# First transfers of a graph network kernel reordered over two queues, and its first bias products moved behind the edge products

## The edit

SyncE loads x in one transfer and then the first chunk in two halves by columns of the slot. ScalarE issues the identity, both index lists, the other constants, the first selector rows and the first bias rows; `eps` gets a tile of its own, set by VectorE. TensorE waits for the identity alone before its transposes, for each half chunk ahead of its three products, and runs the two bias products of the first projection behind the edge products.

```diff
--- before.py
+++ after.py
@@ -111,7 +111,7 @@
         ab = sb("ab", [P, 8])
         pooled, choice0 = rt[:, 80:86], rt[0:1, 56:60]
         lg8, top8 = rt[0:1, 8:16], rt[0:1, 16:24]
-        eps = con[:, K_EPS:K_EPS + 1]
+        eps = sb("eps", [P, 1])
 
         ident = con[:, K_ID:K_ID + P]
         iota = con[:, K_IOTA:K_IOTA + P]
@@ -137,19 +137,13 @@
 
         @block.sync
         def _(sp):
-            for h in range(2):
-                cols_h = slice(h * HALF, (h + 1) * HALF)
-                sp.dma_start(X[:, cols_h], x[:, cols_h]).then_inc(S(f"x{h}_loaded"), 16)
-            sp.dma_start(con[:, :], cst).then_inc(S("con_loaded"), 16)
+            sp.dma_start(X[:, :], x).then_inc(S("x_loaded"), 16)
 
             def load(slot, index):
                 sp.dma_start(ring[:, slot, :], chunks[index]).then_inc(S(f"slot{slot}"), 16)
 
-            load(0, 0)
-            sp.dma_start(sd_i[:, 0, :], src.rearrange("(p t) -> p t", t=ET)).then_inc(S("index_loaded"), 16)
-            sp.dma_start(sd_i[:, 1, :], dst.rearrange("(p t) -> p t", t=ET)).then_inc(S("index_loaded"), 16)
-            sp.dma_start(bsrc[:, 0:D], bias_rows[:, 0:D]).then_inc(S("bias_loaded"), 16)
-            sp.dma_start(selb[:, 0:P], sel[:, 0:P]).then_inc(S("sel0_loaded"), 16)
+            sp.dma_start(ring[:, 0, 0:CH // 2], chunks[0][:, 0:CH // 2]).then_inc(S("front0_loaded"), 16)
+            sp.dma_start(ring[:, 0, CH // 2:CH], chunks[0][:, CH // 2:CH]).then_inc(S("slot0"), 16)
             load(1, 1)
             sp.dma_start(edg, edge.rearrange("(p t) k -> p t k", t=ET)).then_inc(S("edge_loaded"), 16)
             sp.dma_start(we, w_edge.rearrange("p (k f) -> p k f", k=2)).then_inc(S("we_loaded"), 16)
@@ -233,14 +227,16 @@
             def ring_unit(c, turn, bank, lhsT, ks=WHOLE, **kw):
 
 
-                if ks.start == 0:
+                if c == 0:
+                    pe.wait_ge(S("slot0" if ks.start else "front0_loaded"), 16)
+                elif ks.start == 0:
                     pe.wait_ge(S(f"slot{c % SLOTS}"), 16 * (turn + 1))
                 last = unit(bank, lhsT, ring[:, c % SLOTS, :], ks=ks, **kw)
                 if ks.stop == KT:
                     last.then_inc(S("units_done"), 1)
 
 
-            pe.wait_ge(S("con_loaded"), 16)
+            pe.wait_ge(S("ident_loaded"), 16)
             for h in range(2):
                 pe.wait_ge(S("xn_ready"), h + 1)
                 transposes(tiles(xn, h), B[6 + h]).then_inc(S("xn_tr"), 1)
@@ -256,10 +252,6 @@
                 for t in range(ET):
                     last = mm(B[5][:, o:o + P], ohb[:, a, t, :], ohb[:, b, t, :], start=t == 0, stop=t == ET - 1)
             last.then_inc(S("adj_done"), 1)
-            pe.wait_ge(S("sel0_loaded"), 16)
-            pe.wait_ge(S("btab_ready"), 2)
-            for h in range(2):
-                bias(B[2 + h], B_BN, h, start=False, stop=True).then_inc(S("wn_done"), 1)
             pe.wait_ge(S("edge_loaded"), 16)
             pe.wait_ge(S("onehot32_ready"), 1)
             for k in range(2):
@@ -267,8 +259,13 @@
                     last = mm(B[4][:, k * P:(k + 1) * P], edg[:, t, k * P:(k + 1) * P], ohd32[:, t, :],
                               start=t == 0, stop=t == ET - 1)
             last.then_inc(S("eat_done"), 1)
+            pe.wait_ge(S("sel0_loaded"), 16)
+            pe.wait_ge(S("btab_ready"), 2)
+            for h in range(2):
+                bias(B[2 + h], B_BN, h, start=False, stop=True).then_inc(S("wn_done"), 1)
 
             pe.wait_ge(S("we_loaded"), 32)
+            pe.wait_ge(S("con_loaded"), 16)
             pe.wait_ge(S("b5_free"), 1)
 
             mm(B[5][0:1, 2 * P:3 * P], con[:, K_HALF:K_HALF + 1], apT[:, :], start=True, stop=True).then_inc(S("deg_done"), 1)
@@ -667,7 +664,7 @@
             def root(k):
 
                 act.wait_ge(S("var_ready"), k)
-                A(std[:, :], mv[:, 1:2], ACT.Sqrt, bias=eps).then_inc(S("std_ready"), 1)
+                A(std[:, :], mv[:, 1:2], ACT.Sqrt, bias=eps[:, :]).then_inc(S("std_ready"), 1)
 
             def save(out_ap, in_ap, name):
                 A(out_ap, in_ap, ACT.Copy).then_inc(S(name), 1)
@@ -679,10 +676,15 @@
                 return t[:, 3 * h:3 * h + 3, :].rearrange("p k n -> p (k n)")
 
 
-            act.wait_ge(S("first_set"), 1)
+            act.dma_start(con[:, 0:P], cst[:, 0:P]).then_inc(S("ident_loaded"), 16)
+            act.dma_start(sd_i[:, 1, :], dst.rearrange("(p t) -> p t", t=ET)).then_inc(S("index_loaded"), 16)
+            act.dma_start(sd_i[:, 0, :], src.rearrange("(p t) -> p t", t=ET)).then_inc(S("index_loaded"), 16)
+            act.wait_ge(S("first_set"), 2)
             A(std[:, :], mv[:, 1:2], ACT.Sqrt).then_inc(S("first_root"), 1)
-            act.wait_ge(S("con_loaded"), 16)
+            act.dma_start(con[:, P:N_CST], cst[:, P:N_CST]).then_inc(S("con_loaded"), 16)
+            act.dma_start(selb[:, 0:P], sel[:, 0:P]).then_inc(S("sel0_loaded"), 16)
             root(1)
+            act.dma_start(bsrc[:, 0:D], bias_rows[:, 0:D]).then_inc(S("bias_loaded"), 16)
             act.wait_ge(S("xn_tr"), 1)
             save(flat(xnT, 0), h3(B[6]), "xnT0_saved")
             act.wait_ge(S("onehot_dst_ready"), 1)
@@ -883,9 +885,10 @@
                 return V.tensor_scalar(o, i, mv[:, 0:1], rstd[:, 0:1], ALU.subtract, ALU.mult)
 
             V.memset(mv[:, :], 1.0).then_inc(S("first_set"), 1)
-
-            for h in range(2):
-                dve.wait_ge(S(f"x{h}_loaded"), 16)
+            V.memset(eps[:, :], EPS).then_inc(S("first_set"), 1)
+
+            dve.wait_ge(S("x_loaded"), 16)
+            for h in range(2):
                 stats(h, halves(X)[h])
             dve.wait_ge(S("first_root"), 1)
             spread_of(1)
```

## The program it belongs to

```python
edge_index = jnp.stack([src, dst])            # 2048 edges between 128 nodes
xn = _layernorm(x, axis=-1)                   # x is 128 x 768
x = x + _L0_gnn_ref(xn, edge_index, edge_attr_256, ...) + _L0_mix_ref(xn[None], ...)[0]
...
def _L0_gnn_ref(node_features, edge_index, edge_features, Wn, bn, We, be, ...):
    nodes = node_features @ Wn.T + bn         # the first projection
    edge_proj = edge_features @ We.T + be
    for l in range(3):
        msgs = nodes[src] + nodes[dst] + edge_proj
        agg = jax.ops.segment_sum(msgs, dst, num_segments=n)
        combined = jnp.concatenate([nodes, agg], axis=-1)
        h = relu(_layernorm(combined @ W1[l].T + b1[l], ln_g[l], ln_b[l]))
        nodes = h @ W2[l].T + b2[l] + nodes
    ...
```

## The kernel as it stood

| what | us |
|---|---|
| measured, median of 3 runs | 363.94 (363.13 to 365.5) |
| the profiled execution's span | 361.4 |
| TensorE busy | 337.8 (93%) |
| VectorE busy | 136.3 (38%) |
| ScalarE busy | 71.9 (20%) |
| transfers of ring chunks on the chain that ended last | 2% |
| TensorE's wait for the first ring chunk | 1.4 |

### One profiled run, no edit

One profiled execution on the slowest core, in us unless ns is written; L12 is line 12 of the kernel. 1 busy time (PEld: TensorE's weight loads), 2 busy tenths in 40 slices (PEclk: granted clock), 3 DMA queues, 4 the chain that ended last, 5 costly groups with the idle time before them and its releaser, 6 DMA issues.

```text
span 361.4 us, 3473 instructions
## 1 busy us (share of the span) xinstructions
PE 337.8 (93%) x1314; PEld 213.0 (59%) x1314; DVE 136.3 (38%) x255; ACT 71.9 (20%) x136; POOL 4.3 (1%) x9
## 2 busy tenths in 40 slices
PE   1999999999999999999996999999984999999796
PEld 1587656665665565567764555656643566575373
DVE  2840204102320325814404389999015131051323
ACT  2200002000100012213111435522201212124311
POOL 0000000000000001000000100000000000000000
PEclk9999999999999999999998799999996999999899
DMA  8999998868785877777994699997783061000001
GB/s 253 402 364 333 423 414 311 276 247 277 266 327 208 324 276 279 269 264 295 378 453 175 253 424 424 422 353 281 292 304 124 2 215 46 0 0 2 0 0 44
DMA packets 11702, 90.37 MB, mean 250 GB/s; under 512 B 1797, under 2 KB 2309, under 8 KB 2858
## 3 DMA queue, kind: packets, MB, share of 16 engines
q1 hardware_dynamic: 11690, 90.21, 66.6%
HBM read 89.81 MB, written 0.39 MB: 250 GB/s over the span
## 4 chain that ended last, share of the span: by engine, by line
PE 91%; DVE 4%; DMA 2%; issue 1%; ACT 1%; SPq 0%; ACTq 0%; DVEq 0%
PE B L229 68%; PE B L209 4%; PE B L618 3%; PE B L463 2%; DMA ring<-in_chunks 2%; PE B L267 2%; PE B L222 2%; PE B L295 1%; PE B L279 1%; PE B L629 1%; DVE st L871 1%; PE B L282 1%; PE B L217 1%; DVE nodes L883 1%; PE B L257 0%
## 5 line engine op out<-in xcount | busy, mean ns | idle before, releaser
L229 PE MATMUL B<-ring,nodT 128*128 128x384 f32 x288 | 96.5, 486 | 0.0
L229 PEld LDWEIGHTS B<-ring,nodT 128*128 128x128 f32 x288 | 53.7, 190 | 35.0 <-issue 2.3
L229 PE MATMUL B<-ring,zh 128*128 128x384 f32 x144 | 47.6, 486 | 0.0
L229 PEld LDWEIGHTS B<-ring,zh 128*128 128x128 f32 x144 | 26.9, 190 | 17.4
L229 PE MATMUL B<-ring,xnt 128*128 128x384 f32 x96 | 35.3, 518 | 1.4 <-DMA ring<-in_chunks 1.4
L871 DVE BATCH_NORM_STATS2 st<-B 128x6 f32<-128x384 f32 x12 | 6.8, 566 | 70.8 <-PE B L229 68.5
L229 PEld LDWEIGHTS B<-ring,xnt 128*128 128x128 f32 x96 | 19.2, 204 | 14.8 <-issue 4.2
L229 PE MATMUL B<-ring,agg 128*128 128x384 f32 x72 | 23.7, 486 | 0.0
L229 PE MATMUL B<-ring,mix 128*128 128x384 f32 x72 | 23.6, 486 | 0.0
L1093 DVE RECIPROCAL ept<-agg 128x384 f32<-128x384 f32 x8 | 20.4, 2553 | 0.3
L670 ACT ACTIVATE std<-mv,con 128x1 f32<-128x1 f32 x8 | 2.4, 295 | 90.1 <-DVE mv L878 72.5
(11 more groups left out here) (221 smaller groups left out, 330.5 us busy)
## 6 DMA issues: line engine op xcount, KB each, us to landing
ring<-in_chunks SPq DMA_DIRECT2D x64, 1152.0 KB, 5.2
moe<-in_moe_w SPq DMA_DIRECT2D x1, 4608.0 KB, 27.1
vec<-in_vecs SPq DMA_DIRECT2D x1, 2304.0 KB, 11.3
early<-in_chunks SPq DMA_DIRECT2D x2, 1152.0 KB, 15.8
moe<-in_edge SPq DMA_DIRECT2D x1, 2048.0 KB, 13.1
zh<-in_w_edge SPq DMA_DIRECT2D x1, 768.0 KB
early<-in_bias_rows SPq DMA_DIRECT2D x1, 576.0 KB, 26.1
X<-in_x SPq DMA_DIRECT2D x2, 192.0 KB, 2.4
```

The costliest lines, as they stand in the source:

```text
L229: last = mm(bank[:, 0:HALF], lhsT[:, k, :], chunk[:, k * HALF:(k + 1) * HALF], start=start and k == 0, stop=stop and k == KT - 1)
```

## Timing with the edit

The changed kernel took 369.98 us, the median of four executions (365.75, 369.28, 370.67 and 373.24), beside 363.53 us for the kernel before (362.64 to 365.5). The forecast was 363.7 us. The mean granted clocks of the four, in the same order, were 0.977, 0.972, 0.968 and 0.954.

What follows compares the result with a forecast made beforehand. The prediction took the span to be bound by TensorE except at two kinds of places, both touched by the change. 363.94 us minus 1.5 at the start plus 1.25 for the new wait gave 363.7 us, range 362.3 to 365.2.

Steps and rivals of the forecast that it cites:

- The chunk would stop being what TensorE waits for, and the start would come earlier: Kernel start: with the first half chunk issued behind x alone, products start near 7.7 us instead of 9.45, 1.75 us earlier.
- the 0.3 us allowed: Kernel start: extra time for x in one transfer before both halves are read, xnT being saved at about 7.6 us.
- The end of the first projection's 24 passes: First projection: 1.5 us taken as gain, as about 1.0 is left if slow products are tied to the wall clock.
- The moved bias products would make TensorE wait for VectorE's copy of `apT`, 1.25 us net: Behind the edge products: 2.0 us up to and with the degree product, where 0.76 us stood before; loss 1.25 us.
- Everything behind the first projection is the same work, with weights already ahead of it: Rest of the kernel after the first projection: unchanged work, so no further term in the sum.
- The slower outcome that was named: Start gains only 0.5 us as five transfers delay x, new wait costs 1.5 us in full: 364.9 us; no separate chance.

## Review

### Why the prediction was wrong

The main cause of the measured 369.98 us is a fall of TensorE's granted clock from 2.4 to 1.2 GHz in the first 50 us. In the profiled execution of the changed kernel, 7.9 of the 10.0 us between the spans are the same products at a lower clock, from 21 to 25 us and from 35 to 48 us. Three of the four executions had a mean clock of 0.972, 0.968 and 0.954, with 0.976 as the lowest in 63 executions of the kernel before. A mean doesn't say where the clock was lost; the three traces taken of executions at 0.972 or less (call them fallen), of the changed kernel and of two variants of it, all lost it between 21 and 49 us.

How large the first result was is in part the draw. Ten more executions of the same changed kernel had a median of 364.78 us, inside the forecast range, with three fallen ones.

What makes a fall possible is less certain than the fall. The likeliest reason is that TensorE's products start about 1 us earlier. In the traces they start at 8.1 to 8.6 us in the changed kernel and its variants that don't hold them back; of 54 executions of these kernels 25 fell, not counting a variant with products left out, which had none in four. Of 83 executions of kernels that start them at 9.4 us or later none fell: the kernel before, that kernel with the moved bias products, and the changed kernel with both new waits removed and its products held back until the second chunk landed (362.52 us; without the hold half of its executions took 365.2 to 365.7 us). On one chip the count was 13 of 30 against 0 of 41, on a second 9 of 20 against 0 of 19. So the move of the bias products isn't enough for a fall. But only the held-back kernel tells the early start from the new order of the transfers, and it ran on a third chip, on which no kernel fell and the unheld one never ran. The early start as the reason is therefore argued, not shown.

Point by point:

- **The chunk would stop being what TensorE waits for, and the start would come earlier: right, though not in size.** Products began at 8.12 us, 1.33 us earlier, where 1.75 had been worked out. x in one transfer cost more than the 0.3 us allowed: statistics began at 4.14 us instead of 3.19. The end of the first projection's 24 passes moved by 2.40 us, not 1.5, since fewer of them ran in the slow stretch at the start (9.54 us for all instead of 10.61). That part is luck of the execution: with the same early start they took 8.82 to 10.42 us in other traces. The gain itself is real. With both new waits removed, executions whose clock held had a median of 360.29 us beside 362.73 before.
- **The moved bias products would make TensorE wait for VectorE's copy of `apT`, 1.25 us net: right in kind and nearly in size.** With the bias products moved and nothing else changed, the kernel took 364.34 us beside 362.73, about 1.6 us (ratio 1.0044), with 1.64 us of idle time in the trace.
- **"Everything behind the first projection is the same work, with weights already ahead of it": this step failed.** It is the same work, but not at the same clock, and the sum had no term for that. The fallen executions of the changed kernel, six of 14 (three of the first four, three of the ten later ones), took 369.28 to 373.63 us, a median of 371.35; the eight others had a median of 364.0 us. The difference of 7.4 us is what the forecast lacked, in size and in that it comes and goes. That the eight lie within 0.3 us of the forecast of 363.7 is luck in part: a gain at the start larger than forecast and the late constants, which the forecast lacked as well, pull in opposite directions.
- **The landing of the constants had no term in the sum: a second step that failed.** The prediction counted what the new order of transfers does for x and the first chunk, and left out that the iota columns now stood behind other small transfers in a second queue. They landed 9.1 to 12.2 us after their issue instead of 3.7, and TensorE idled 0.41 to 2.85 us for the one-hot matrices made from them. Issued by SyncE at nearly the same moment, the same 201 KB landed after 5.9 us; with iota in one transfer beside the identity nothing waited. Where the clock held, this is worth 1.9 us (the eight at 364.0 against seven at 362.1 with iota beside the identity); on one and the same chip it is 1.75 (363.84 against 362.09 with the constants issued by SyncE). Where the clock fell, it is worth about 5.3 us (371.35 against 366.07 with iota beside the identity). In the one trace of such an execution the clock fell a second time behind the standstill; whether that explains the rest isn't shown.
- **The slower outcome that was named, 364.9 us by a late x and the new wait in full, wasn't the one that came.** x was late and the wait whole, but the products still started 1.33 us earlier, and the loss came from the clock.

My first theory for the experiments, that the late iota was the main cause with the clock as its consequence, fell too. With both waits removed, five of ten executions still lost 5.0 us. Why one execution falls and the next, with the same schedule, doesn't, isn't settled. In two traces of kernels that start early, one with both waits removed and one with only the wait for `apT` removed, TensorE was busy for the same 3.68 us between 26 and 30 us, and from 30 to 41 us the granted clock was 0.55 in one and 1.00 in the other. The Trainium skill, "TensorE: Matmul & The Clock Gate", section "What's actually happening", says that "the default state is throttled, and activity releases the throttle", and that the number of slow products at a kernel's start varies from run to run. The traces agree on both points: the first weight loads come 0.64 us apart and later ones 0.32, and in two executions of the same changed kernel the 24 passes took 9.54 and 8.82 us. A lead that no run tests lies there. In the seven traces of kernels that start their products early, the wide spacing lasted until about 9.6, 9.9, 10.3, 10.6, 11.4, 12.3 and 13.2 us, and the three with a fall are the middle ones, 10.3, 10.6 and 11.4. Whether a fall needs the sparse stretch (short products of 128 columns and of one row, behind the edge products) to come at a certain time, or to be sparse, or both, stays open.

### What to carry to other kernels

A start that comes a microsecond earlier also moves every sparse stretch of TensorE behind it. In these kernels the granted clock then fell in some executions and not in others, so judge such a change by all executions with their mean clocks and not by one trace, and run the kernels to be compared on one chip. A second queue for small early transfers isn't a fast lane while the first one streams large rows: put what an early instruction needs (here 64 KB of iota) into the first transfer of that queue, or behind the first weight chunk on the first queue, in front of the rest of the bulk. When products are moved, follow the order of the engine that drains them: a copy that was hidden behind other products may now release the next one.

### What the runs showed of the hardware that had not been expected

- The two queues took turns packet by packet: 669 packets of 7.0 KB and 652 of 0.5 KB in 12.2 us, with nearly equal counts in every 2 us from 4 us on. The small queue so got 0.31 MB while the other moved 4.66 MB. The same transfer landed after 9.1, 10.5 and 12.2 us in three executions.
- The granted clock fell to half at 31 us though TensorE was recorded as busy for 4.68 of the 5 us in front of the fall, with no wait longer than 0.32 us. An idle time of 1.64 us in front of the same stretch, in the kernel with only the bias products moved, whose products start late, brought no fall in ten executions.
- In the first microseconds of products the passes came at twice their later distance while the record shows a granted clock of 1.00. Weight loads of the changed kernel, columns as in the timeline, start 0.64 us apart:

```profile
9.56 0.34 PEld L223 LDWEIGHTS B<-ring,xnt 128*128 128x128 f32 x1 [0.30 <-issue]
10.20 0.34 PEld L223 LDWEIGHTS B<-ring,xnt 128*128 128x128 f32 x1 [0.30 <-issue]
10.84 0.34 PEld L223 LDWEIGHTS B<-ring,xnt 128*128 128x128 f32 x1 [0.30 <-issue]
```

  Later passes of the same form follow each other by about 0.32 us (12 in 3.87 us in the chain of the kernel before). So the granted clock on the page doesn't show the slow stretch at the start.
